# One opening stage, fp16 queries in the shared attention, and the feed-forward of each local layer's first group among the last three attention steps

## The edit

- The load of x, the first LayerNorm and the turning of the weights are one stage. x comes in four parts with a semaphore each, and the weights are turned among the rows. GpSimd makes the first identity, the deviations of the rows, and then the rest of the constants.
- In the causal attention the tiles' constant parts are filled after the first head's sines and roots and not ahead of them.
- In the local stage the first group's feed-forward (transposes, both hidden products of its three chunks, Gelu, gating) is done in the last three steps. The tail starts with the second group. The last group's statistics come after the second group's products, and two table parts are computed in each of groups 1 to 3.
- In the shared attention the turned rows and the query weights are split into an fp16 part and an fp16 rest. A query product is three fp16 matmuls into one bank instead of one fp32 matmul. GpSimd splits the weights in the stage ahead; the output bias is added at the attention's start.

```diff
-                pool.memset(part, value).then_inc(cleared, 1)
-                pool.wait_ge(cleared, n + 1)
+            def fillings():
+                parts = [(unit[:], 1 / M_UNIT)]
+                for n in range(2):
+                    parts += [(q_hm[n][HD:P, :], 0.0), (k_lm[n][HD:P, :], 0.0), (k_lm[n][HD:HD + 2, :], M_UNIT)]
+                pool.wait_ge(lo_ready, 1)
+                for n, (place, value) in enumerate(parts):
+                    pool.memset(place, value).then_inc(cleared, 1)
+                    pool.wait_ge(cleared, n + 1)
             for h in range(-2, HEADS + 1):
                 for slot in range(2 * NQ):
                     half_quarter(h, slot)
-def load_stage(nc, ps, stage, const, x, x_in, loads):
+                    if (h, slot) == (-1, 0):
+                        fillings()
...
+def opening_stage(nc, ps, stage, const, x, x_in, loads, wqkv, wo2, tabs, normw, xn_h, xn_l, WT_h, WT_l, WoD, cosw, sinw):
+    NW = 3 * HEADS * HD // P // QG
+    JOBS = [("x", g) for g in range(2)] + [("qkv", 0), ("qkv", 1), ("x", 2), ("qkv", 2), ("x", 3)] + \
+        [("qkv", n) for n in range(3, NW)] + [("o", n) for n in range(HEADS // QG)]
+    X_IN, QKV_IN, TABS_IN, O_IN = 16, 16, 48, 32
...
+        def destination(n):
+            what, f = JOBS[n]
+            if what == "x":
+                cols = slice(f * QG * P, (f + 1) * QG * P)
+                return xn_h[:, cols], xn_l[:, cols]
+            if what == "qkv":
+                heads = slice(8 * (f % 2), 8 * (f % 2) + 8)
+                return tuple(w[:, f // 2, heads, :].rearrange("p h e -> p (h e)") for w in (WT_h, WT_l))
+            return WoD[:, 1 + 4 * f:5 + 4 * f, :].rearrange("p h e -> p (h e)"), None
...
-            sp.dma_start(x[:], x_in[0].rearrange("(t p) c -> p t c", p=P)).then_inc(loaded, 16)
...
-        jobs = [("qkv", f) for f in range(NW // 4)] + [("o", f) for f in range(HEADS // 4)]
+            for g in range(GROUPS):
+                rows = x_in[0, g * QG * P:(g + 1) * QG * P, :]
+                sp.dma_start(x[:, QG * g:QG * g + QG, :], rows.rearrange("(t p) c -> p t c", p=P)).then_inc(x_loaded[g], 16)
+            sp.dma_start(wqkv[:], loads["wqkv"]).then_inc(qkv_loaded, 16)
+            sp.dma_start(tabs[:], loads["tabs"]).then_inc(tabs_loaded, 16)
+            for a, name in enumerate(("q_norm", "k_norm")):
+                sp.dma_start(normw[:, a, :], loads[name]).then_inc(tabs_loaded, 16)
+            for a in range(2):
+                sp.dma_start(wo2[:, :, a, :], loads["wo"]).then_inc(o_loaded, 16)
         @block.tensor
         def _(pe):
-            for n, (what, f) in enumerate(jobs):
+            pe.wait_ge(made["ident"], 1)
+            for n, (what, f) in enumerate(JOBS):
+                if what == "x":
+                    pe.wait_ge(xn_done, QG * f + QG)
+                elif what == "qkv":
+                    pe.wait_ge(qkv_loaded, QKV_IN)
+                else:
+                    pe.wait_ge(o_loaded, O_IN)
...
+                    pe.wait_ge(high_out, n - 7)
+                    pe.wait_ge(low_out, min(n - 7, len(SPLIT)))
+                for m in range(QG):
+                    if what == "x":
+                        src = xn[:, QG * f + m, :]
+                    elif what == "qkv":
+                        src = wqkv[:, QG * f + m, :]
+                    else:
+                        src = wo2[:, QG * f + m].rearrange("p a e -> p (a e)")
                     mm = nc.tensor.transpose(ps[:, n % 8, m * P:(m + 1) * P], src, const["ident"][:])
                 mm.then_inc(turned, 1)
...
+            for n in range(len(JOBS)):
                 act.wait_ge(turned, n + 1)
...
+                nc.scalar.activation(destination(n)[0], ps[:, n % 8, :], ACT.Copy).then_inc(high_out, 1)
...
+            def statistics(g):
+                dve.wait_ge(x_loaded[g], X_IN)
+                for t in range(QG * g, QG * g + QG):
+                    nc.vector.bn_stats(stats[:, t, :], x[:, t, :]).then_inc(stats_done, 1)
+                for t in range(QG * g, QG * g + QG):
+                    dve.wait_ge(stats_done, t + 1)
+                    nc.vector.bn_aggr(mv[:, t, :], stats[:, t, :]).then_inc(mv_done, 1)
+            def normed(g):
+                dve.wait_ge(rstd_done, g + 1)
+                dve.wait_ge(mv_done, QG * g + QG)
+                for t in range(QG * g, QG * g + QG):
+                    nc.vector.tensor_scalar(xn[:, t, :], x[:, t, :], mv[:, t, 0:1], rstd[:, t:t + 1], ALU.subtract, ALU.mult).then_inc(xn_done, 1)
+            def low(n):
+                high, rest = destination(n)
+                dve.wait_ge(high_out, n + 1)
+                nc.vector.tensor_tensor(rest, ps[:, n % 8, :], high, ALU.subtract).then_inc(low_out, 1)
+            def tables(a):
...
-            for n in range(NW // 4):
-                dve.wait_ge(emptied, n + 1)
...
+            statistics(0)
+            statistics(1)
+            for g in range(2):
+                normed(g)
+                statistics(g + 2)
+            low(0)
+            normed(2)
+            low(1)
+            normed(3)
+            for n in SPLIT[2:]:
+                low(n)
+            for a in range(2):
+                tables(a)
...
+        def _(pool):
+            pool.memset(const["ones"][:], 1.0).then_inc(filled, 1)
+            pool.memset(const["eps"][:], LN_EPS).then_inc(filled, 1)
...
+            make_identity(pool, const["ident"], zeroed["ident"], made["ident"])
+            pool.wait_ge(filled, 3)
+            for g in range(GROUPS):
+                cols = slice(QG * g, QG * g + QG)
+                pool.wait_ge(mv_done, QG * g + QG)
+                pool.tensor_tensor(veps[:, cols], mv[:, cols, 1], const["eps"][:].to_broadcast([P, QG]), ALU.add).then_inc(veps_done, 1)
+                pool.wait_ge(veps_done, g + 1)
+                pool.tensor_tensor(rstd[:, cols], veps[:, cols], const["minus_half"][:].to_broadcast([P, QG]), ALU.pow).then_inc(rstd_done, 1)
+            for n in names[1:]:
+                make_identity(pool, const[n], zeroed[n], made[n])
+            pool.memset(const["mask"][:], 0.0).then_inc(mask_zeroed, 1)
...
+            pool.memset(const["mask_all"][:], -1e30).then_inc(filled, 1)
+            pool.memset(WoD[:, 0, :], 0.0).then_inc(filled, 1)
...
+        F_TURN, F_OUT = (0, 6, 6, 6), (0, 1, 1, 1)
+        def hidden_bank(u, what):
+            if u < NCH:
+                return ((1, 4, 1), (2, 0, 2))[what][u]
+            return 2 + 2 * what + u % 2
...
+                pool.wait_ge(f_added, i * GROUPS + 1)
                 pool.tensor_tensor(xf[:, 1:NT], xf[:, 1:NT], b2[:].unsqueeze(1).to_broadcast([P, NT - 1, C]), ALU.add)\
                     .then_inc(b2_added, 1)
...
+                def turn_normed(g):
+                    pe.wait_ge(hn_ready, i * NT + QG * g + QG)
+                    if g == 0:
+                        pe.wait_ge(raw_ready, i * NT + NT)
+                    else:
+                        pe.wait_ge(pT_outB, i * NT + NT)
+                        pe.wait_ge(hnT_out, i * GROUPS + g)
+                    for m in range(QG):
+                        mm = nc.tensor.transpose(ps[:, F_TURN[g], m * P:(m + 1) * P], hn[g % 2][:, m, :], const["ident"][:])
+                    mm.then_inc(hnT_turned, 1)
...
+                def hidden(g, n):
+                    u, (c, w) = g * NCH + n, HCH[n]
+                    if n == 0:
+                        pe.wait_ge(hnT_out, i * GROUPS + g + 1)
+                    if u == 0:
+                        pe.wait_ge(v_out, i * NT + NT)
+                    elif u == 3:
+                        pe.wait_ge(y_added, i * NT + NT)
+                    elif u == 4:
+                        pe.wait_ge(g_out, i * (GROUPS * NCH) + 3)
+                    for what, ready, freed in ((1, g_ready, g_out), (0, a_ready, hh_ready)):
+                        if u >= 2:
+                            pe.wait_ge(freed, i * (GROUPS * NCH) + u - 1)
+                        nc.tensor.matmul(ps[0:w, hidden_bank(u, what), :], w1[:, what * HID + c:what * HID + c + w], hnT[g % 2][:],
+                                         start=True, stop=True).then_inc(ready, 1)
...
+                def feed_out(g):
+                    if g == 0:
+                        pe.wait_ge(g_out, i * (GROUPS * NCH) + 2)
+                    elif g >= 2:
+                        pe.wait_ge(f_added, i * GROUPS + g)
+                    for m in range(QG):
+                        for n, (c, w) in enumerate(HCH):
+                            if m == 0:
+                                pe.wait_ge(hh_ready, i * (GROUPS * NCH) + g * NCH + n + 1)
+                            mm = nc.tensor.matmul(ps[:, F_OUT[g], m * P:(m + 1) * P], hh[g % 2][n][0:w, m * P:(m + 1) * P], w2[0:w, n, :],
+                                                  start=(n == 0), stop=(n == NCH - 1))
+                    mm.then_inc(f_ready, 1)
...
+                    if tau == NT + 1:
+                        turn_normed(0)
```

(163 more changed lines are left out.)

109 lines of the change are left out of this document (29 added, 80 removed).

## The computation

```python
x = x + _L0_attn_ref(_layernorm(x, axis=-1), ...)   # causal, 16 heads of 64, RMS norm and rotation of q and k
x = x + _L0_ffn_ref(_layernorm(x, axis=-1), ...)    # 2 layers of windowed attention and gated feed-forward
x = x + _L1_attn_ref(_layernorm(x, axis=-1), ...)   # 16 query heads, one k and v head shared by all
x = x + _L1_ffn_ref(_layernorm(x, axis=-1), ...)    # 8 experts, the top 2 of each row
```

```python
h = shift_token(x)
qkv = h @ wqkv                                # 128 -> 3 * 512
q, k = rotary_xpos(l2norm(q) * qs, l2norm(k) * ksc)
x = x + local_attention(q, k, v) @ wo         # 8 heads, windows of 64 that see the one before
h = shift_token(x)
h = (h - mu) / jnp.sqrt(var + 1e-05) * lg + lb
a, g = jnp.split(h @ w1 + b1, 2, axis=-1)     # 128 -> 2 * 341
x = x + (a * jax.nn.gelu(g, approximate=False)) @ w2 + b2
```

```python
q = (x @ Wq + bq).reshape(B, S, H, DK)
k = x @ Wk + bk
v = x @ Wv + bv
w = jax.nn.softmax(jnp.einsum('bshd,btd->bhst', q, k) / np.sqrt(DK), axis=-1)
return jnp.einsum('bhst,btd->bshd', w, v).reshape(B, S, H * DV) @ Wo + bo
```

## The kernel as it stood

| | us |
| --- | --- |
| median of 3 runs | 3061.74 |
| the profiled execution's own time | 3059.7 |
| its span | 3057.8 |
| TensorE (PE) busy | 2784.5 (91%) |
| VectorE (DVE) busy | 2404.2 (79%) |
| GpSimd (POOL) busy | 2052.8 (67%) |
| ScalarE (ACT) busy | 1765.1 (58%) |
| mean granted TensorE clock, share of full speed | 0.975 |

### One profiled run, no edit

How to read it: one execution, slowest core, us unless ns; L and a number is a source line. 1 busy time by engine, 2 the same in 40 slices (tenths; PEclk the granted TensorE clock), 3 DMA queues, 4 the chain that set the end, 5 groups by cost and what they waited for, 6 DMA issues and landing times. The chain is left out here.

```text
span 3057.8 us, 55024 instructions
## 1 busy us (share of the span) xinstructions
PE 2784.5 (91%) x20032; PEld 1458.3 (48%) x20032; DVE 2404.2 (79%) x2994; ACT 1765.1 (58%) x3685; POOL 2052.8 (67%) x1559
## 2 busy tenths in 40 slices
PE   3899999999999788788769999999999999999899
PEld 2445545554554345545534444444444444444576
DVE  4777677767777489489468988888888888888677
ACT  3666666666666478378335555555555555555587
POOL 3799899989998677267246666666666666666432
PEclk8999999999999999999879999999999999999899
DMA  4000000000000021011000000000000000000100
GB/s 91 1 1 1 1 1 1 1 1 1 1 1 1 21 55 32 23 35 32 18 1 1 1 1 1 1 1 1 1 1 1 1 1 1 1 1 1 29 29 16
DMA packets 44801, 31.49 MB, mean 10 GB/s; under 512 B 24638, under 2 KB 37488, under 8 KB 44528
## 3 DMA queue, kind: packets, MB, share of 16 engines
q1 hardware_dynamic: 44528, 27.91, 3.9%
HBM read 17.41 MB, written 1.05 MB: 6 GB/s over the span
## 5 line engine op out<-in xcount | busy, mean ns | idle before, releaser
L1639 POOL TENSOR_TENSOR at_acc_pool<-at_acc_pool,at_pT 128x512 f32<-128x512 f32 x576 | 741.8, 1288 | 401.3 <-ACT at_pT L1508 373.0
L1508 ACT ACTIVATE at_pT<-ps 128x512 f32<-128x512 f32 x1024 | 555.9, 595 | 395.8 <-PE ps L1425 386.6
L639 POOL TENSOR_TENSOR at_acc<-at_acc,at_pT 128x512 f32<-128x512 f32 (+3 forms) x512 | 615.0, 1201 | 104.0 <-ACT at_pT L405 36.7
L1540 DVE TENSOR_REDUCE at_negm<-ps 128x1 f32<-128x2048 f32 x256 | 586.0, 2289 | 22.7 <-PE ps L1406 8.9
L1434 PE MATMUL ps<-at_pT,V 128*64 128x256 f32 x4096 | 498.5, 385 | 0.7 <-ACT at_pT L1508 0.7
L405 ACT ACTIVATE at_pT<-ps 128x512 f32<-128x512 f32 (+3 forms) x640 | 307.0, 532 | 194.4 <-PE ps L247 117.9
L509 DVE TENSOR_REDUCE at_negm<-ps 128x1 f32<-128x128 f32 (+15 forms) x256 | 324.8, 1285 | 112.4 <-PE ps L278 109.6
L1424 PE MATMUL ps<-at_q_hh,k_hl 128*128 128x512 f16 x1024 | 393.6, 384 | 0.9 <-ACT at_pT L1508 0.9
L1425 PE MATMUL ps<-at_q_ml,k_uh 128*128 128x512 f16 x1024 | 388.9, 380 | 0.0
L1434 PEld LDWEIGHTS ps<-at_pT,V 128*64 128x64 f32 x4096 | 271.3, 136 | 220.2 <-issue 108.1
L261 PE MATMUL ps<-at_pT,at_V 128*64 128x512 f32 (+3 forms) x1280 | 282.2, 544 | 0.6 <-ACT at_pT L405 0.6
(11 more groups left out here) (260 smaller groups left out, 5640.6 us busy)
## 6 DMA issues: line engine op xcount, KB each, us to landing
loc_vs<-loc_v SPq DMA_DIRECT2D x64, 128.0 KB, 2.3
moe_w<-L_ffn_w SPq DMA_DIRECT2D x16, 256.0 KB, 2.9
loc_wqkv<-L_ffn_wqkv SPq DMA_DIRECT2D x3, 768.0 KB
wo<-L_attn_wo SPq DMA_DIRECT2D x2, 512.0 KB
wq<-L_attn_Wq SPq DMA_DIRECT2D x2, 512.0 KB, 9.1
out<-x SPq DMA_DIRECT2D x4, 256.0 KB, 2.5
loc_h<-xf SPq DMA_DIRECT2D x8, 127.0 KB
loc_wo<-L_ffn_wo SPq DMA_DIRECT2D x3, 256.0 KB
```

Source lines behind the costliest of these rows:

```text
L639: pool.tensor_tensor(mine[:, cols], first[:, cols], pT[(s + kt) % RING][:, cols], ALU.add).then_inc(added, 1)
L1508: nc.scalar.activation(pT[kt % RING][:], ps[:, ST + kt % 2, :], ACT.Exp).then_inc(probs_ready, 1)
L1540: nc.vector.tensor_reduce(negm[u % 2][:, m:m + 1], ps[:, MX:MX + 4, :].rearrange("p b n -> p (b n)"), AX_X, ALU.max, negate=True).then_inc ...
L1639: pool.tensor_tensor(mine[:], first[:], pT[b][:], ALU.add).then_inc(added["pool"], 1)
```

## Timing with the edit

The edit saved 1.6% of the run time.

The changed kernel takes 3015.25 us, the median of 4 runs (3014.62 to 3016.85), against 3062.77 us before (3059.7 to 3065.42, 4 runs on the same chip). The ratio is 0.9842, 95% interval 0.983 to 0.9853, so some 48 us or 1.6% less.

A forecast was written before the change was run, and what follows sets the result against it. It took four places to have different limits: serial opening stages, GpSimd's fillings, local-stage waits and TensorE's slots. Terms -10 - 6.5 - 19 - 18 + 3 = -50 us gave 3011 us, between 2996 and 3030; faster 0.96.

The forecast's parts named there:

- The four limits that the forecast named: Opening: serial stages; causal attention: GpSimd's fillings before the sines; local stage: DVE and TensorE waits; shared attention: TensorE's slots.
- the merged opening: Opening: one stage with x loaded in four parts starts big loads some 5 us earlier, drops two barriers; about 10 us.
- the fillings: Causal attention's start: GpSimd's constant-tile fillings moved behind the first sines, which start about 6.5 us earlier.
- the local stage: Two local layers: first group's products done inside the last steps; 9.5 us left per layer, 19 us for both.
- the queries: Shared attention: six fp16 products take 0.65 us against an fp32 pair's 0.97; 0.3 us in 64 units, 18 us.
- the stage ahead of them: Stage before the shared attention: more copies on ACT and eight splits on GpSimd cost about 3 us.
- The forecast's own rows: Shared attention: fp32 query pair 0.97 us, six 256-column fp16 products 0.65 us, 64 units; put down as 18 us.
- The cost of the inserted work: Local stage's last steps: inserted work lies mostly in waits but costs perhaps 4 us a layer.
- The strongest way to the other side: Local steps held over 10 us a layer by Gelu, and fp16 products over 0.97 us: about 3070 us; slower 0.02.
- Its other condition: Shared attention: the short fp16 products with six weight loads take longer than 0.97 us; slower 0.02.

## Review

### Why the prediction was right

The forecast was 50 us less and 3011 us; measured were some 48 us less and 3015.25 us. The cause is not one thing but three stretches that each got shorter on their own path, and between the two traces they add up: the shared attention 20.5 us, the opening 13.2 us, the local stage 12.7 us, with 1.8 us given back in between, 44.6 us in all.

The four limits that the forecast named are the ones that the traces show. That the sum came out so close is in part luck: the merged opening, the fillings and the local stage gave 9.6 us less than forecast together, the queries and the stage ahead of them 4.4 us more. And the traced execution before the change was a fast one, so the medians are 3 us further apart than the traces.

- **The fp16 queries were forecast at 18 us and gave 20.5; this is the largest part and the best shown.** TensorE has no idle time there, so what matters is the time from one matmul's start to the next one's. The fp32 pair held 0.97 us, six 256-column fp16 products hold 0.67 us. 60 of the 64 pairs lie between the first and the last output product of this attention, where the clock granted to TensorE is 1.00 in both traces: 60 times 0.30 us is 18.0 us, and that stretch went from 1239.4 to 1221.4 us. The other 2.5 us lie in the first four pairs, which start at a granted clock of 0.50, the level of 1.2 GHz; from the first query product to the first score product it was 3.07 us and is 2.45 us. The forecast's own rows (0.97 less 0.65 us, 64 times) give 20.5 us; the 18 that it put down was a slip in the sum.
- **Two runs show that it is the time of the slots.** With fp32 queries put back in the changed kernel the span grew by 20.0 us; with one of the three products left out it shrank by 12.6 us, where two slots of 0.108 us in 64 units are 13.8. The Trainium skill, "FP8 and Floating Point Precision", section "TensorE Precision Notes", says that a true fp32 product takes four passes through the array. This case agrees roughly: 0.97 us for two products of 256 columns is 0.48 us each, 4.5 times the 0.11 us of one in fp16. Three fp16 products for one in fp32 are a gain although there are three times as many instructions, since their weight loads add nothing: 0.11 us from start to start, each with a load of its own, is half of the 0.22 us of a 512-column product.
- **The opening was forecast at 10 us for the merged stage and gave 7.6.** That two stage ends fall away and the big loads start earlier was read rightly. What was not counted is the load queue: the output weights come last, behind the tables and the norm weights, whose issues last 5.70 and 5.77 us, and TensorE waited 5.40 us for them, until 24.85 us.
- **The later fillings were forecast at 6.5 us and gave 5.6.** The first head's sines wait for GpSimd alone. They start 6.9 us earlier after the first projection, a little more than forecast; 1.3 us of it is lost again in the chain up to the first score product, 0.9 us of that in GpSimd's inverse roots (6.33 us for 5.41). With the fillings put back in front, the stretch from the first projection to the first score product went from 30.9 to 36.6 us and the span grew by 4.9 us.
- **The local stage was forecast at 19 us and gave 12.7 between the traces; by them this is the term that was mis-sized most.** The forecast took 13.5 us a layer as the gain, since the second group's hidden products would start 4.5 us after the last attention step instead of 18, and 4 us a layer as the cost of the work put into the steps. The start was read rightly, and it came even sooner: 2.9 us after the last step (1245.49 less 1242.58), before 18.3 us. What was wrong is that the tail from there on would stay as it was: it took 32.5 us and not 25.7, so that from the last step on 8.6 us a layer were gained (44.0 to 35.4). DVE takes its work in the order of the program, and the wait that it had before the shifted rows' DMA (8.06 us) came back as one of 4.13 us before the next layer's weights, which are loaded behind those rows. TensorE stood idle for 5.13 us of the 6.8 us too many, and in the window from 1262 to 1267 us, behind that, its granted clock was 0.66, a mean of the 2.4 and the 1.2 GHz level; from 1242 to 1262 us it was 1.00, and from 1267 us on again.
- **The cost of the inserted work was 2.7 us in the first layer and nothing in the second, where 4 us each were forecast.** From the first step's add to the last step's it took 141.4 us instead of 138.7 in the first layer, and 141.3 us before and after in the second. There the old kernel's last steps ran at a mean granted clock of 0.74 (1455 to 1481 us), and the changed kernel's, with the inserted products in TensorE's gaps, at 1.00 (1440 to 1465 us). Another 1.7 us was lost between the first layer's last add and the second's first one (43.6 to 45.3 us), where the mean granted clock of the first 20 us was 0.91 before and 0.74 after the change.
- **How much of the 19 us is missing is less sure than the traces make it look.** With the old local stage put back the traced execution was 13.8 us longer, but it was the fastest of four, and the medians are 17.3 us apart.
- **The wait for the weights is part of the missing gain, but not all that stands there.** With the table products and the waiting add moved behind the next group's products, the kernel took 3011.19 us and the tail 32.5 us, where 28.6 us would be a tail without any hold-up (35.4 less the 6.8 us by which it took 32.5 and not 25.7). GpSimd's add of the bias, 4.24 us over 1920 elements, then held a DVE operation of 0.34 us for 4.25 us.
- **It was the work in the last steps, not the new order of DVE's waits, that made the local gain.** With the old stage put back and only DVE's order changed in it, the kernel took 3035.22 us, no less than the 3032.53 us with the old stage as it was.
- **The stage ahead of the shared attention was forecast to lose 3 us and lost 1.1.** GpSimd's eight splits of the weights ended before DVE's last operation. They were not free: four of DVE's LayerNorm products took 4.41 us beside them instead of 1.1; but the bias adds that stood there before the change had done the same (3.99 us).
- The strongest way to the other side, a Gelu table load that holds up the last steps by over 10 us a layer, did not come: the table load took 1.28 us while TensorE had the first group's second hidden products to do, and the steps grew by 2.7 us in that layer. Its other condition, six fp16 products slower than the fp32 pair's 0.97 us, did not come either: they took 0.67 us.

What was not run: the opening stage with the output weights loaded earlier. That its 2.4 us are missing because of the order of the loads is read from the trace alone. An earlier load would not be free, since the 16 DMA engines were almost fully busy from 2 to 16 us (a share of 0.89 or more), though only at 0.30 to 0.36 from 16 to 20 us. It could give some 3 us at most, an estimate from the ends of DVE (25.99 us) and ScalarE (28.95 us) in that stage.

### What to carry to other kernels

Where an engine is busy without a gap, count the time from start to start of its instructions and multiply by how often they come: 0.30 us in each of 60 pairs is just the 18.0 us that the stretch at full clock lost, and the rest lay in the four pairs ahead of it, two of them at the lower clock. Where a gain is to come from moving work out of the way of a wait, follow the in-order engine further to the next instructions that wait for a DMA or for another engine, since the first of them takes the old wait's place: here three stood in a row, the DMA of the rows (8.06 us), the DMA of the weights (4.13 us) and GpSimd's bias add (4.25 us), and each hid the next. The reorder that only let the first wait pass gained nothing here. Where small differences are read from one trace, look first at where its execution lies among the others: here it was 3 to 4 us under the median for three of the kernels.

### What the runs showed of the hardware

A DVE operation can be held for the whole length of a GpSimd operation. The LayerNorm product of 128x128 elements (tensor_scalar, fp32, from SBUF to SBUF) takes 0.34 us; the one that started 0.07 us after GpSimd's 4.24 us add took 4.25 us and ended just behind it, in both layers. The table products of 128x1024 elements, 1.21 us by themselves, took 2.48 us before the change and 2.52 us after it, partly beside the same add: of the 2.52 us, 1.44 lay beside it and 1.08 behind it. Not every operation is held: a gating product that reads one input from PSUM took its usual 0.75 us beside the add (at 1266.26 us, before the change). The Trainium skill, "GPSIMD Engine Reference", section "1. Specifications", says that GpSimd's SBUF interfaces are shared with VectorE, with contention when VectorE's instruction is in a 2-port mode or has two SBUF inputs. The trace agrees that the two get in each other's way, here for all that was left of GpSimd's instruction. The table products have two SBUF inputs and the gating product one; which port mode the held LayerNorm product ran in, no row shows.

The issue of a load can hold its queue for longer than the load's size explains. Of two equal loads of 32 KB, which spread a row of 64 values over all partitions, the first held it for 5.77 us and the second, right behind it, for 0.69 us; before the change they took 4.72 and 0.43 us. So the length is not the load's own, and the queue probably waits for room behind the loads issued earlier; what it waits for no row shows.
